# Dropping the first eight keys by a comparison and a product instead of sixteen replacements

## What was changed

The first eight maxima of both kinds of keys are found as before, now for four heads in a step. What drops them from the keys is no longer a replacement for each head and kind, but one comparison of `wkey` with the eighth maximum for four heads at once, and one product of both kinds of keys with its result. The keys lie side by side in `pair` for that. From tile 5 on, the maxima of `wkey` and the result of the comparison lie in PSUM bank 5. The copies of `gate` in front of the first instruction behind a wait are left out; the waits stay. The constant `place_code` moves to other columns of bank 5.

```diff
--- before.py
+++ after.py
@@ -95,11 +95,12 @@
         s16 = mem.take(HP * TOPK).rearrange("p (h c n) -> p h c n", h=FH, c=2)
         i16 = mem.take(HP * TOPK, I32).rearrange("p (h c n) -> p h c n", h=FH, c=2)
         iw = mem.take(HP * TOPK, I32).rearrange("p (h c n) -> p h c n", h=FH, c=2)
-        gate = mem.take(2)
         one = mem.take(1)
         place_of = mem.take(2, I32)
         left = [mem.take(NK) for _ in range(2)]
-        cand, c1, taken, wkey, ikey = (mem.take(FH * NC).rearrange("p (h n) -> p h n", h=FH) for _ in range(5))
+        cand, c1, taken = (mem.take(FH * NC).rearrange("p (h n) -> p h n", h=FH) for _ in range(3))
+        pair = mem.take(2 * FH * NC).rearrange("p (k h n) -> p k h n", k=2, h=FH)
+        wkey, ikey = pair[:, 0], pair[:, 1]
         cidx = mem.take(FH * NC, I32).rearrange("p (h n) -> p h n", h=FH)
         pcode = mem.take(FH * NC, I32).rearrange("p (h n) -> p h n", h=FH)
         best = mem.take(FH * 16).rearrange("p (h n) -> p h n", h=FH)
@@ -690,7 +691,6 @@
             nc.gpsimd.memset(half, -0.5).then_inc(consts, 1)
             nc.gpsimd.memset(place_of[:, 0:1], NK << LOW).then_inc(econst, 1)
             nc.gpsimd.memset(place_of[:, 1:2], 1 << LOW).then_inc(econst, 1)
-            nc.gpsimd.memset(gate, 0.0).then_inc(econst, 1)
             nc.gpsimd.memset(one, 1.0).then_inc(econst, 1)
             nc.gpsimd.iota(pcode, pattern=[[0, FH], [1, NC]], base=8, channel_multiplier=0).then_inc(econst, 1)
             pool.wait_ge(consts, 3)
@@ -726,7 +726,7 @@
 
                 if isinstance(u, int) and u == 0:
                     pool.wait_ge(pcd, 1)
-                    pool.wait_ge(econst, 5)
+                    pool.wait_ge(econst, 4)
                 at_least(pool, key, u)
                 steps.all()
                 n0 = steps.count(nc.gpsimd.tensor_tensor(iw, i16, place_of.unsqueeze(1).unsqueeze(3)
@@ -1153,24 +1153,22 @@
                     nc.vector.tensor_scalar(y_sb[e][:, t, :], x1[e][:, t, :], mve[:, t, 0:1], chain[5][:, t:t + 1],
                                             ALU.subtract, ALU.mult).then_inc(e_out, 1)
 
-            dve.wait_ge(econst, 5)
+            dve.wait_ge(econst, 4)
             nc.vector.tensor_scalar(pcode, pcode, PBITS, None, ALU.logical_shift_left).then_inc(pcd, 1)
 
             def bits(ap):
                 return ap.bitcast(I32)
 
             steps = Steps(dve, dve_step)
+            HH = FH // 2
+            top_at, low_at, kept_at = {}, {}, {}
 
             def search(tile, h):
 
                 if h % (FH // 2) == 0:
                     sim_taken(dve, tile, 2 * h // FH)
-                    if h:
-                        nc.vector.tensor_copy(gate[:, 0:1], gate[:, 1:2])
                 if h == 0:
                     at_least(dve, cix, tile * len(SEGS))
-
-                    nc.vector.tensor_copy(gate[:, 0:1], gate[:, 1:2])
                 s, i = s16, i16.bitcast(U32)
                 src = [sim[:, (2 * h + c) * NK:(2 * h + c + 1) * NK] for c in range(2)]
                 top = [steps.count(nc.vector.max(s[:, h, c, 0:8], src[c])) for c in range(2)]
@@ -1226,24 +1223,56 @@
                 steps.after(low)
                 nc.vector.tensor_tensor(ik, bits(mark), cidx, ALU.bitwise_or).then_inc(key, 1)
 
+            def first_keys(v):
+
+                if isinstance(v, int) and v < NA:
+                    return kA, taken[:, 0:HH]
+                return (psum[5][:, 184:184 + P].rearrange("p (h n) -> p h n", h=FH),
+                        psum[5][:, 312:312 + HH * NC].rearrange("p (h n) -> p h n", h=HH))
+
             def extract(v, s):
+
+                wtop, low = first_keys(v)
+
+                def tops(half, lo):
+
+                    return [steps.count(nc.vector.max(o[:, h, lo:lo + 8], k[:, h, :]))
+                            for h in range(half * HH, (half + 1) * HH) for k, o in ((wkey, wtop), (ikey, kB))][-1]
+
+                def below(half):
+
+                    hs = slice(half * HH, (half + 1) * HH)
+                    steps.after(top_at[half])
+                    low_at[half] = steps.count(nc.vector.tensor_tensor(
+                        low, wkey[:, hs], wtop[:, hs, 7:8].to_broadcast([P, HH, NC]), ALU.is_lt))
+
+                def keep(half):
+
+                    hs = slice(half * HH, (half + 1) * HH)
+                    steps.after(low_at[half])
+                    kept_at[half] = steps.count(nc.vector.tensor_tensor(
+                        pair[:, :, hs], pair[:, :, hs], low.unsqueeze(1).to_broadcast([P, 2, HH, NC]), ALU.mult))
 
                 if s == 0:
                     dve.wait_ge(key, v + 1)
                     steps.all()
-                both = [(k, o, h) for h in (2 * s, 2 * s + 1) for k, o in ((wkey, kA), (ikey, kB))]
-                a = [steps.count(nc.vector.max(o[:, h, 0:8], k[:, h, :])) for k, o, h in both]
-                b = []
-                for n, (k, o, h) in enumerate(both):
-                    steps.after(a[n])
-                    b.append(steps.count(nc.vector.match_replace(k[:, h, :], o[:, h, 0:8], k[:, h, :], 0.0)))
-                for n, (k, o, h) in enumerate(both):
-                    steps.after(b[n])
-                    steps.count(nc.vector.max(o[:, h, 8:16], k[:, h, :]))
+                    top_at[0] = tops(0, 0)
+                elif s == 1:
+                    top_at[1] = tops(1, 0)
+                    below(0)
+                elif s == 2:
+                    keep(0)
+                    steps.after(kept_at[0])
+                    below(1)
+                    tops(0, 8)
+                else:
+                    keep(1)
+                    steps.after(kept_at[1])
+                    tops(1, 8)
 
             def decode(v):
 
-                a = bits(kA.rearrange("p h n -> p (h n)"))
+                a = bits(first_keys(v)[0].rearrange("p h n -> p (h n)"))
                 b = bits(kB.rearrange("p h n -> p (h n)"))
                 at_least(dve, wsp, v)
                 tok_filled(dve, v - 1)
@@ -1330,9 +1359,9 @@
             dve.wait_ge(iconst, 2)
             dve.wait_ge(o_ev, NG)
             nc.vector.tensor_copy(psum[5][:, 0:P], iota.rearrange("p c t -> p (c t)").bitcast(F32)).then_inc(iconst, 1)
-            nc.vector.tensor_copy(psum[5][:, 256:256 + NC], pcode[:, 0, :].bitcast(F32)).then_inc(iconst, 1)
+            nc.vector.tensor_copy(psum[5][:, P:P + NC], pcode[:, 0, :].bitcast(F32)).then_inc(iconst, 1)
             dve.wait_ge(iconst, 4)
-            place_code = psum[5][:, 256:256 + NC]
+            place_code = psum[5][:, P:P + NC]
             numbers = psum[5][:, 0:P].bitcast(BF16).rearrange("p (c t) -> p c t", c=P)
 
             def one_hots(k, par, kk, q):
```

## What the kernel has to compute

```python
s1, i1 = jax.lax.top_k(sim[0], K)            # K = 16, of 64
s2, i2 = jax.lax.top_k(sim[1], K)
all_idx = (i1[..., :, None] * NUM_KEYS + i2[..., None, :]).reshape(B, T, HEADS, K * K)
all_scores = (s1[..., :, None] + s2[..., None, :]).reshape(B, T, HEADS, K * K)
final_scores, pk = jax.lax.top_k(all_scores, K)
final_idx = jnp.take_along_axis(all_idx, pk, axis=-1)
wd = expert_down[final_idx]
wu = expert_up[final_idx]
hidden = jnp.einsum('btd,bthkd->bthk', x_norm, wd)
hidden = jax.nn.gelu(hidden, approximate=False)
hidden = hidden * jax.nn.relu(final_scores)
out = jnp.einsum('bthk,bthkd->btd', hidden, wu)
```

## The kernel as it stood

| what | before |
|---|---|
| time, median of 3 runs | 1147.44 us (1147.17 to 1150.76) |
| profiled execution | 1148.26 us, span 1146.5 us |
| TensorE (PE) busy | 1027.0 us (90%) |
| VectorE (DVE) busy | 909.1 us (79%), 4747 instructions |
| GpSimd (POOL) busy | 646.9 us (56%) |
| chain that ended last, by engine | PE 71%, DVE 16%, issue 4%, POOL 3% |

### Profiler output for the unedited kernel

One profiled execution on the slowest core, in us unless ns is written; L12 is line 12 of the kernel. 1 busy time (PEld: TensorE's weight loads), 2 busy tenths in 40 slices (PEclk: granted clock), 3 DMA queues, 4 the chain that ended last, 5 costly groups with the idle time before them and its releaser, 6 DMA issues.

```text
span 1146.5 us, 27990 instructions
## 1 busy us (share of the span) xinstructions
PE 1027.0 (90%) x10088; PEld 722.1 (63%) x10088; DVE 909.1 (79%) x4747; ACT 395.0 (34%) x741; POOL 646.9 (56%) x798
## 2 busy tenths in 40 slices
PE   5899979877868685689999999999999999999998
PEld 3434444323313223577888888888888888888887
DVE  3776557989999999699999899998989999834110
ACT  2266645543444452222222222222222222222211
POOL 6330510433021325997887868878688787867511
PEclk9799989987989788679999999999999999999999
DMA  7534225131221103510000000000100010010000
GB/s 207 142 131 142 92 83 155 58 104 40 84 69 44 51 7 109 214 73 6 23 21 21 23 21 17 27 11 27 32 11 23 22 32 12 26 32 2 1 19 10
DMA packets 60346, 63.81 MB, mean 56 GB/s; under 512 B 7184, under 2 KB 56592, under 8 KB 59696
## 3 DMA queue, kind: packets, MB, share of 16 engines
q1 hardware_dynamic: 59728, 61.63, 16.9%
q10 hardware_dynamic: 480, 0.39, 0.2%
HBM read 42.34 MB, written 19.66 MB: 54 GB/s over the span
## 4 chain that ended last, share of the span: by engine, by line
PE 71%; DVE 16%; issue 4%; POOL 3%; ACT 2%; DMA 2%; SPq 1%; ACTq 0%; DVEq 0%; POOLq 0%
PE bank L1393 68%; DVE mem L1303 4%; PE bank L1396 3%; DVE mem L1352 1%; SPq L507 1%; DMA parts_d<-mem 1%; DVE mem L1180 1%; DVE mem L1179 1%; ACT mem L989 1%; DVE mem L1239 1%; DVE mem L1184 1%; DVE mem L1176 1%; DVE mem L1188 0%; POOL mem L786 0%; POOL mem L794 0%
## 5 line engine op out<-in xcount | busy, mean ns | idle before, releaser
L1393 PE MATMUL bank<-mem 128*128 128x32 bf16 (+6 forms) x9608 | 978.5, 274 | 81.3 <-DVE mem L1303 32.6
L1393 PEld LDWEIGHTS bank<-mem 128*128 128x128 bf16 (+4 forms) x9608 | 669.4, 122 | 345.7 <-issue 153.9
L862 POOL TENSOR_TENSOR mem<-mem 128x1536 bf16<-128x1536 bf16 x128 | 352.9, 2763 | 101.6 <-DVE mem L1347 55.0
L1303 DVE TENSOR_REDUCE mem<-bank 128x1 f32<-128x512 f32 x256 | 167.8, 683 | 58.7 <-PE bank L1393 57.8
L989 ACT ACTIVATE mem<-bank 128x512 f32<-128x512 f32 x256 | 148.0, 602 | 180.7 <-PE bank L1393 179.6
L1352 DVE TENSOR_TENSOR mem<-mem,bank 128x2048 bf16<-128x2048 bf16 x128 | 155.0, 1213 | 68.0 <-PE bank L1393 67.8
L1044 ACT COPY mem<-bank 128x512 f32<-128x512 f32 x128 | 75.0, 586 | 110.6 <-PE bank L1393 110.6
L869 POOL TENSOR_TENSOR mem<-mem 128x512 f32<-128x512 f32 x64 | 81.6, 1274 | 50.9 <-ACT mem L1033 50.9
L1396 PE MATMUL bank<-mem 128*128 128x128 f32 (+3 forms) x480 | 75.1, 288 | 34.9 <-DVE mem L1097 11.4
L1396 PEld LDWEIGHTS bank<-mem 128*128 128x128 f32 (+3 forms) x480 | 55.4, 141 | 75.1 <-issue 44.1
L723 POOL TENSOR_TENSOR mem<-mem 128x32 f32<-128x32 f32 (+5 forms) x224 | 45.8, 243 | 96.5 <-DVE mem L1188 96.5
(11 more groups left out here) (109 smaller groups left out, 744.0 us busy)
## 6 DMA issues: line engine op xcount, KB each, us to landing
mem<-parts_d SPq DMA_DIRECT2D x186, 64.0 KB, 2.3
parts_d<-mem SPq DMA_DIRECT2D x16, 384.0 KB, 3.0
mem<-in_L_ffn_expert_down SPq DMA_DIRECT2D x16, 256.0 KB, 2.8
downT_d<-mem SPq DMA_DIRECT2D x16, 256.0 KB, 3.1
mem<-downT_d SPq DMA_DIRECT2D x4, 1024.0 KB, 7.7
mem<-in_L_ffn_expert_up SPq DMA_DIRECT2D x4, 1024.0 KB, 11.3
tok_d<-mem SPq DMA_DIRECT2D x16, 160.0 KB, 1.8
mem<-tok_d SPq DMA_DIRECT2D x16, 160.0 KB, 2.4
```

Source lines behind the costliest of these rows:

```text
L862: nc.gpsimd.tensor_tensor(ow[q % 2], i0, i1, ALU.mult).then_inc(ow_rdy, 1)
L1303: nc.vector.tensor_reduce(nmx[g % 2][:, i % TB, i // TB:i // TB + 1], psum[n % 3][:, :], AX.X, ALU.max, negate=True).then_inc(s_max, 1)
L1393: return nc.tensor.matmul(o, l, r, start=first, stop=last)
```

## On the chip

Run time stayed within half a per cent, down by 0.3%.

| | before | changed |
|---|---|---|
| median of 20 runs of each, taken side by side | 1149.20 us | 1147.44 us |
| lowest to highest | 1146.40 to 1155.37 us | 1141.89 to 1150.12 us |
| profiled execution | 1148.26 us, span 1146.5 us | 1146.33 us, span 1144.5 us |
| VectorE busy, instructions | 909.1 us, 4747 | 890.2 us, 4235 |
| chain that ended last | PE 71%, DVE 16% | PE 72%, DVE 15% |

The ratio is 0.997, with a 95% interval of 0.9958 to 0.9982. By 1149.2 us that is 3.4 us faster, between 2.1 and 4.8 us. It rests on all twenty runs of each (their means are 1150.00 and 1146.66 us); the two medians alone lie only 1.8 us apart. VectorE is busy 18.9 us less in the traces. So most of what was taken from VectorE did not change the time.

The account below looks back on a forecast made before the run. VectorE's extraction was taken to bound five tiles, TensorE the rest. Per tile 2.88 + 0.24 - 1.58 = 1.54 us, 7.7 us for five, three quarters counted as 5.9 us: 1141.5 us, between 1137.5 and 1146.0.

Parts of the forecast that it names:

- the second part: Stretch with TensorE busy all of 30.00 us, where the tiles after the first five are chosen; forecast gain nothing.
- the first part: Stretch with VectorE busy 29.63 of 30 us, TensorE 24.07; five tiles chosen there, 7.7 us before the discount.
- The size for one tile: Extraction of one tile: 2.88 us replacements plus 0.24 us copies removed, 1.58 us added, net 1.54 us.
- The replacements' 2.88 us: Sixteen replacements of found values removed per tile, four of which take 0.72 us of the chain.
- The discount of a quarter: Three quarters of five tiles' 7.7 us counted, 5.9 us, as TensorE, ScalarE or waits may limit the extraction steps.
- The way to a slower end: Five tiles: waits lengthen steps, TensorE idles, clock falls; some 1 us each, 1152.5 us; chance of over 0.3% slower 0.04.

## Review

### Why the prediction was off

The change drops the first eight keys by a comparison and a product in place of sixteen replacements a tile, and leaves out small copies. The forecast was 1141.5 us, 5.9 us less than the time of before that I had; the time came out 3.4 us lower by the ratio (2.1 to 4.8), 0.3%. The direction was right, and so was that the eleven tiles of the second part give nothing. The changed kernel's 1147.44 us lie above the forecast's upper bound of 1146.0 us. The time of before moved too, from 1147.44 us in the three runs that I had to 1149.20 us in twenty; with the measured gain and the first of these, the time would have been 1144.0 us and within the range. But the gain itself was forecast too high: 5.9 us lies outside 2.1 to 4.8 us.

**The main cause of the measured outcome** is that only the extractions of tiles 1, 2 and 3 of the first part pay, three of sixteen, because there the chain of waits runs through VectorE's extraction in the kernel before, and that each became 1.12 us shorter: 12.45 us from the building of the keys to their decoding became 11.33 us. Three times that and some 0.7 us of copies (an estimate) are 4.1 us, and 3.4 us were measured. With the replacements left out in tiles 1, 2 and 3 alone, 4.65 us of VectorE's time vanished and the kernel was 4.4 us faster (2.6 to 6.2); with them left out in tiles 0 and 4 alone it was not faster (ratio 1.0017, interval 1.0001 to 1.0033), though tile 0's extraction was 1.54 us shorter.

**Where the prediction failed: "Five of the sixteen tiles are chosen in the first part, where the chain of waits runs through VectorE's extraction".** I had read VectorE's busy share (29.63 of 30 us in one window) and pieces of the chain from tiles 2 and 3, and multiplied by five. For tile 0 the chain of the kernel before ran from 226 to 241 us through a store, GpSimd's splitting of the projections and a load. For the first two steps of tile 4, at 435 to 439 us, it ran through TensorE and ScalarE; behind these two steps the reciprocals of attention waited 0.27 us for TensorE in the trace before, and in the changed one 2.16 us. (In the two other kernels that keep the replacements in tile 4 they waited 0.08 and 1.09 us, so only a part of this is time saved in the extraction.) The last step of tile 4 is on the chain, but the 0.11 us by which it became shorter (1.81 to 1.70 us) changed nothing: from its start to TensorE's next matmuls it is 6.16 us before and 6.19 us after. In tile 0 the trace of the changed kernel shows no gain that could arrive: from key building to decoding it took 14.84 us instead of 14.12. The kernel with the new extraction in the first part alone, which is the same there, took 13.90 us, so this time moves from one execution to the next.

**The size for one tile** was forecast as 1.54 us, of which 0.24 us for the copies. Without them 1.30 us were forecast and 1.12 us measured. The replacements' 2.88 us held. The comparison was well estimated (0.30 us; 0.28 us measured). The product was not: I had taken 0.49 us, the piece of the chain of another pass over 400 elements, and from the start of the product to the start of what waits for it there are 0.60 us. The trace of before had this number: in tile 1 that other pass starts at 287.48 us, and what waits for it at 288.09 us, 0.61 us later. Its piece of the chain is shorter because it begins only when the instruction in front has ended.

**The discount of a quarter** stood for TensorE becoming the limit where a step gets shorter, and the sum had a slip in it: three quarters of 7.7 us are 5.8 us, not 5.9. Its reason can be seen. In the trace of the changed kernel the chain passes to TensorE after the first step of tile 2 (340.22 us), in the kernel before only after the third (349.54 us). What it cost is not shown. By the ratios, 9.1 us of 9.2 arrived with neither comparison nor product in the first part, 4.4 us of 4.65 without replacements in tiles 1 to 3, and 3.4 us of 4.1 with the change; the intervals of 1.4 to 2.3 us to either side allow three quarters as well as all.

**The second part**, forecast as nothing: right. From the key building of tile 5 to that of tile 15 it is 467.1 us in the kernel before, and 467.0 us with the new extraction in the second part alone; every kernel run here takes 467.0 or 467.1 us. TensorE is busy 30.00 of 30 us in the window from 540 to 570 us.

**The way to a slower end** was that products and comparisons hold the row maxima up, TensorE idles and its granted clock falls. As a whole it did not come, though in tile 0 product and comparison did make the extraction longer, 14.84 us instead of 14.12 in the profiled execution, in a place that was not on the chain. Without comparison and product in the first part's tiles, which takes a further 5.2 us of VectorE's time out of tiles 1 to 3 and some out of tiles 0 and 4, the kernel was 5.6 us faster still. The mean granted clock was not lower either: 0.9425 over the 20 runs of the changed kernel, and 0.9447 over 12 runs with the new extraction in the first part alone, against 0.9395 over the 23 runs of the kernel before beside the latter. Whether the slightly higher clock is a part of the gain or comes of it, these runs don't tell.

In a single execution the clock can move the time by half of the gain. Over 433 to 439 us of the changed kernel's trace, around the last reciprocals of attention, the granted clock was 0.60, and four matmuls that take 0.64 us in the chain of the kernel before took 1.10 us. From these reciprocals to the residual addition that follows there are 6.27 us in this trace and 4.51 us in the trace before. So of 4.1 us by which this trace led at the last row maximum (406.3 against 410.4 us), 2.0 us were left at the end. The new extraction does not force this: with the new extraction in the first part alone the same stretch took 4.51 us at a clock of 1.00. In the other traces it took 4.51 or 4.52 us as well, but for the one with comparison and product three times, where it took 6.32 us at a clock of 0.63. How often it happens, eight traces don't tell.

### What to carry to other kernels

- Before a saving is multiplied by the number of places, look at the chain of waits at each of them. A busy share of 99% of an engine in one window says nothing about the next; here three of five places that looked alike paid.
- Cost an instruction whose result the next one needs by the distance from its start to that next start (0.60 us), not by the piece that the chain gives to a similar one (0.49 us). Taking the work from between two dependent groups saves less than its length: leaving out 0.72 us of replacements between two groups of four searches gave 0.39 us a step, and the second group then waited 0.23 us for the first.
- A VectorE operation with two inputs in SBUF can lose time beside GpSimd where the single-input instructions that it replaces lose none: a product of 0.56 us took 1.34 us there, a replacement 0.20 us as elsewhere. Count that where GpSimd works.

### What the runs showed of the hardware that was not expected

**VectorE's two-input operations beside GpSimd.** While the keys of tile 0 are extracted, GpSimd splits projections. The changed kernel's comparison (L1246) and product (L1253) on VectorE, and then its GpSimd, in that stretch:

```profile
231.75 1.11 DVE L1246 TENSOR_TENSOR mem<-mem 128x200 f32<-128x200 f32 x1
...
236.65 1.34 DVE L1253 TENSOR_TENSOR mem<-mem 128x400 f32<-128x400 f32 x1
```

```profile
231.49 1.16 POOL L775 TENSOR_TENSOR mem<-mem 128x512 bf16<-128x512 f32 x1
232.60 0.85 POOL L803 TENSOR_TENSOR mem<-mem 128x256 f32<-128x256 f32 x1
233.39 1.02 POOL L769 CAST mem<-mem 128x512 bf16<-128x512 f32 x1
...
236.40 1.15 POOL L775 TENSOR_TENSOR mem<-mem 128x512 bf16<-128x512 f32 x1
237.51 1.06 POOL L803 TENSOR_TENSOR mem<-mem 128x256 f32<-128x256 f32 x1
```

The comparison takes 1.11 us instead of 0.35, the product 1.34 instead of 0.56. GpSimd's instructions lengthen too: the cast, 0.61 us at 228.89, takes 1.02 us beside the product at 233.39 and the comparison at 233.98, and the sum of L803 takes 1.06 us beside the product at 236.65; in the kernel before they took 0.61 and 0.73 us at the same places. The replacements that stood there before kept 0.20 us in tile 0 as elsewhere. The trace of the kernel before shows the same on a pass of tile 0's key building with two SBUF inputs, 1.42 us at 225.60 us instead of 0.57, beside GpSimd's L775, which took 1.36 us instead of 1.16. The Trainium skill, SBUF — State Buffer, section "Who interferes with whom", says that a VectorE instruction with two SBUF inputs contends with a GpSimd instruction that reads SBUF, and one with at most one SBUF input, outside the two-port modes, does not; the trace agrees. In the second part one input of the comparison and of the product lies in PSUM, and GpSimd is busy 25.74 of 30 us in the window from 540 us. The groups by shape of the changed kernel (busy us, mean ns, idle before):

```profile
L1253 DVE TENSOR_TENSOR mem<-mem,bank 128x400 f32<-128x400 f32 x22 | 12.4, 562 | 0.2
...
L1246 DVE TENSOR_TENSOR bank<-mem,bank 128x200 f32<-128x200 f32 x22 | 7.9, 361 | 0.4
...
L1253 DVE TENSOR_TENSOR mem<-mem 128x400 f32<-128x400 f32 x10 | 6.4, 637 | 0.0
...
L1246 DVE TENSOR_TENSOR mem<-mem 128x200 f32<-128x200 f32 x10 | 4.6, 461 | 0.2
```

The means are 562 and 361 ns there, and 637 and 461 ns over the first part's tiles, in which both inputs are in SBUF. That also agrees with the section.

**The spread of the runs goes with the clock.** The 20 runs of the changed kernel lie 8.2 us apart, with mean granted clocks from 0.937 to 0.950. The fastest, 1141.89 us, had 0.950; the slowest, 1150.12 us, 0.939. The correlation of time and clock over the 20 is -0.80. From 540 us on the granted clock is 1.00 in all eight traces, and from the key building of tile 5, at 512 to 534 us, to the end of the span each took 628.4 us. So the traces differ before that, in the part in which TensorE often waits and the granted clock moves between its two levels (2.4 and 1.2 GHz).
